# Graph convolutions on eight cores: the attention product h·hᵀ as nine products of rounded parts

## The chip, the cores and the metric

The kernel runs on all 8 cores of one Trainium2 chip. Each core handles 8 of the 64 graphs, and the cores exchange nothing. The time is the device time of the slowest core in microseconds (us). Three runs of the kernel before gave 364.6, 365.21 and 365.69 us.

## The reference, cut to what matters

The input is x of 64 x 128 x 384 and an adjacency matrix of 128 x 128 for each graph. Four layers follow one another, each with a residual: an attention with 12 heads, a graph convolution, a pair of graph convolutions, and another attention with 12 heads. Each layer starts from h = max(layernorm(x), 0). A convolution for one graph is:

```python
u = h @ h.T / sqrt(384)                      # 128 x 128: the attention product
delta = softmax(u) * adjacency
attn = delta / (sum(delta, axis=-1) + 1e-10)
hl, hs, hr = h @ Wl.T + bl, h @ Ws.T + bs, h @ Wr.T + br
ctx = (attn * upper) @ hl + diag(attn)[:, None] * hs + (attn * lower) @ hr
o = relu((ctx - mean(ctx)) / sqrt(var(ctx) + 1e-12) * gamma + beta)
```

There are three convolutions in a row for each graph (the second takes the first's result through a layernorm, the third the second's directly), so 24 convolutions on each core.

## The kernel before, in words

Every engine has one program written out by hand, and semaphores join them. The order of each program is the order of calls in `kernel.py`. The first attention fills steps 0 to 7, the convolutions steps 8 to 31 (c = 0 to 23, one graph each), the last attention steps 32 to 39.

Matrix products that need much precision are made from rounded parts. ScalarE writes a copy of a matrix rounded to the type fp32r (`..._high`), another engine subtracts it from the matrix for the rest (`..._low`, also fp32r), and TensorE adds three products: high by high, high by low, low by high (the helper `product`, lines 349 to 351). The other products are plain fp32 ones; in the trace each of those stands as two records on TensorE and two weight loads.

For convolution c, h of its graph (`hs`) is transposed by TensorE in three pieces of 128 x 128 into one bank (`transpose_g`, line 602, into `gT_bank`). ScalarE copies the bank twice (`keep_gT`): line 846 as fp32 into `gT`, which is a part of the tile `qT`, and line 847 rounded into `gT_high`, a part of the tile `odd_high`. GpSimd then subtracts the second from the first (`split_gT`, line 1003) into `gT_low`, a part of `odd_low`. The attention product u, also called Gram product here, is made from the fp32 copy: three fp32 matmuls of 128 x 128 by 128 columns (`gram`, line 612).

The three projections of h (left, right, own) are each three chunks of three products of 128 x 128 by 384 columns (`project`), 27 products for a step. VectorE adds their biases (line 1255). `mix` (lines 625 and 627) multiplies the masked attention with `left` and `right` in fp32, and VectorE adds the part of the diagonal (`mix_own`, line 1303), then normalises (lines 1309, 1317, 1325).

In TensorE's step c stand, in this order: the projections of c, the mix of c, the transpose of the weighted attention of c+1 (line 590), the transposes of h of c+3, and the Gram product of c+2. In VectorE's step c: the end of convolution c-1 (mix, mean, masks, centre, scale), `left` of c, the weighting of the attention of c+1 with `adj` (line 1273), the residual of c-1, `denom` and `denom_eps` (lines 1279 and 1285), `right` and `own` of c. In GpSimd's step c: the deviation of c-1 (lines 1008, 1011), the split of h of c+2 (line 1003), then splits of the weights that the next pass needs, in thirds (line 969).

Before the change TensorE waits for these signals around the transposed h: `gram` for ScalarE's fp32 copy (`gT_kept`), `transpose_g` for ScalarE's rounding of the graph before (`gT_rounded`, since then the bank is free), `project` for GpSimd's rest (`gT_split`).

Of the kernel before, what the change touches and what calls it, by code (L numbers as in the profile page):

```python
# [55 lines left out]
PARTS = 3  # L56


def build(nc, x_in, adj_in, consts_in, weights_in, vectors_in, out):
    with ExitStack() as ctx:  # L60
# [3 lines left out]
        def sem(name):  # L64
            return ctx.enter_context(nc.semaphore(name))
# [46 lines left out]
        def graphs(ap, count):  # L112
            return ap[:, 0:count * FEATURES].rearrange("p (g c n) -> p g c n", g=count, c=CHUNKS)

        gT_high, gT_low = graphs(odd_high, PARTS), graphs(odd_low, PARTS)
        odd_queries = qT[:, 1].rearrange("p c b n -> p (c b n)")
        gT = graphs(odd_queries, 2)
        left, right = (odd_queries[:, k * FEATURES:(k + 1) * FEATURES] for k in (2, 3))
        own = sb("own", [128, FEATURES])
        out_squares, in_squares = (probsT[:, m].rearrange("p g n -> p (g n)")[:, 0:FEATURES] for m in range(2))  # L120
# [33 lines left out]
            sem(s) for s in ("probsT_made", "probsT_kept_act", "probsT_kept_dve", "headsT_made", "headsT_rounded",  # L154
                             "headsT_kept"))
        y_made, res_made, y_kept = (sem(s) for s in ("y_made", "res_made", "y_kept"))
        gT_made, gT_kept, gT_rounded, gT_split, u_made, u_max_found, u_max_scaled, u_exp_done = (
            sem(s) for s in ("gT_made", "gT_kept", "gT_rounded", "gT_split", "u_made", "u_max_found", "u_max_scaled",
                             "u_exp_done"))
        left_made, left_kept, right_made, right_kept, own_made, own_kept = (  # L160
            sem(s) for s in ("left_made", "left_kept", "right_made", "right_kept", "own_made", "own_kept"))
# [184 lines left out]
        def _(pe):  # L346
# [101 lines left out]
            def scores(a):  # L448

                n = a // GROUP  # L450
                if a % GROUP == 0:

                    pe.wait_ge(q_kept, CHUNKS * n + CHUNKS)
                    wait_k(n, CHUNKS - 1)
                if a == GRAPHS:
                    for kept in (left_kept, right_kept, gT_rounded, attnT_kept):
                        pe.wait_ge(kept, CONVS)
                elif a > 0:
                    pe.wait_ge(scores_kept, CHUNKS * a)
                for m in range(CHUNKS):  # L460
                    for g in range(PER_CHUNK):
                        at = slice(g * HEAD, (g + 1) * HEAD)
                        mm = pe.matmul(score_bank[g][:, m * NODES:(m + 1) * NODES], qT[at, n % 2, m, a % GROUP],  # L463
                                       kT[at, n % 2, m, a % GROUP], start=True, stop=True,
                                       tile_position=(g * HEAD, 0))
                mm.then_inc(scores_made, 1)
# [117 lines left out]
            def transpose_attn(c):  # L584
                pe.wait_ge(e_adj_done, c + 1)
                if c > 1:
                    pe.wait_ge(attnT_kept, c)
                if c == CONVS - 1:
                    pe.wait_ge(gT_rounded, CONVS)
                pe.transpose(attnT_at(c), e_adj[:], ident).then_inc(attnT_made, 1)  # L590

            def transpose_g(c):
                if c < 2 * GRAPHS:
                    pe.wait_ge(h_made, normalised_conv(c) + 1)
                else:
                    wait_conv_done(pe, c - GRAPHS)
                if c == 0:
                    pe.wait_ge(scores_kept, CHUNKS * GRAPHS)
                else:
                    pe.wait_ge(gT_rounded, c)  # L600
                for k in range(CHUNKS):
                    mm = pe.transpose(gT_bank[:, k * 128:(k + 1) * 128], hs[:, c % GRAPHS, k * 128:(k + 1) * 128], ident)  # L602
                mm.then_inc(gT_made, 1)

            def gram(c):
                pe.wait_ge(gT_kept, c + 1)
                if c > 0:
                    pe.wait_ge(e_adj_done, c)
                if c == 1:
                    pe.wait_ge(attnT_kept, 1)  # L610
                for k in range(CHUNKS):
                    mm = pe.matmul(u_at, gT[:, c % 2, k], gT[:, c % 2, k], start=k == 0, stop=k == CHUNKS - 1)  # L612
                mm.then_inc(u_made, 1)

            def mix(c):
# [96 lines left out]
        def _(act):  # L712
# [127 lines left out]

            def keep_gT(c):
                act.wait_ge(gT_made, c + 1)
                if c > 1:

                    act.wait_ge(gT_split, c - 1)
                act.copy(flat(gT[:, c % 2]), gT_bank[:, 0:FEATURES]).then_inc(gT_kept, 1)
                act.copy(flat(gT_high[:, c % PARTS]), gT_bank[:, 0:FEATURES]).then_inc(gT_rounded, 1)  # L847

            def conv_exponentials(c):
# [79 lines left out]
        def _(pool):  # L929
# [59 lines left out]
            def attention_step(u, a):  # L989
                if a == GRAPHS - 3:  # L990
                    deviation_in_step(u - 1)
                if a == GRAPHS - 2:
                    split_gT(0)
                if a % GRAPHS + 1 < GRAPHS:
                    normalise_probs(a + 1)
                add_out_bias(a)
                if GRAPHS - 3 <= u < FIRST_CONV:
                    split_weight(SPLIT_IN_STEP[u])
                    deviation_in_step(u)

            def split_gT(c):
                pool.wait_ge(gT_rounded, c + 1)
                pool.tensor_tensor(flat(gT_low[:, c % PARTS]), flat(gT[:, c % 2]), flat(gT_high[:, c % PARTS]).bitcast(F32),  # L1003
                                   ALU.subtract).then_inc(gT_split, 1)

            def out_deviation(c):
                pool.wait_ge(o_squared, c + 1)
# [5 lines left out]
            def convolution_step(u, c):  # L1013
                if c > 0:
                    out_deviation(c - 1)
                else:
                    split_gT(1)
                if c + 2 < CONVS:
                    split_gT(c + 2)
                split_third(u - 1, 0)  # L1020
                split_third(u - 2, 2)
                split_third(u - 1, 1)
                deviation_in_step(u)
# [27 lines left out]
        def _(dve):  # L1051
# [157 lines left out]
            def attention_step(u, a):  # L1209
# [17 lines left out]
                    invert_sums(a + 1)  # L1227
                keep_probsT(a, 0)
                split_headsT(a - 1)
                if t + AHEAD < GRAPHS:  # L1230
                    invert_sums(a + 1)
                keep_probsT(a, 1)
# [24 lines left out]
            def split_attn(c):  # L1257

                dve.wait_ge(attnT_made, c + 1)
                dve.tensor_tensor(attn_leftT[:], attnT_at(c), later, ALU.mult)  # L1260
                dve.tensor_tensor_reduce(out=on_diagonal[:], in0=ident, in1=attnT_at(c), scale=1.0, scalar=0.0,
                                         op0=ALU.mult, op1=ALU.add, accum_out=diag[:, c % 2:c % 2 + 1]
                                         ).then_inc(diag_done, 1)
                dve.tensor_tensor(attn_rightT[:], attnT_at(c), earlier, ALU.mult).then_inc(attnT_kept, 1)

            def conv_max(c):
                dve.wait_ge(u_made, c + 1)
# [70 lines left out]
            def convolution_step(u, c):  # L1338
# [15 lines left out]
                    dve.wait_ge(vectors_loaded[pass_of_conv(c)], 16 * len(vectors_in[pass_of_conv(c)]))  # L1354
                keep_side(c, left, left_bank, BL, left_made, left_kept)
                if c == 0:
                    split_attn(0)
                    keep_side(c, right, right_bank, BR, right_made, right_kept)
                    conv_max(1)
                if not last:  # L1360
                    weigh_with_adj(c + 1)
                if c > 0:
                    keep_convolved(c - 1)
                if not last:
# [105 lines left out]
```

## Time and profile before

| | |
|---|---|
| median of three runs | 365.21 us (364.6 to 365.69) |
| the profiled execution's own time | 365.1 us |
| its span on the slowest core (core 7) | 363.0 us; the others 360.7 to 362.0 |
| busy share of the span | TensorE 95%, its weight loads 83%, VectorE 76%, ScalarE 59%, GpSimd 49% |
| chain of work that ended last | TensorE 70%, VectorE 15%, ScalarE 10% |
| granted TensorE clock | 1.00 in the mean of core 7 |
| Gram product, line 612 | 144 records of 128 columns (24 graphs, 3 chunks, 2 records) |

Busy time is the time in which an engine has an instruction in work. TensorE's matmuls overlap in the records, since an instruction's latency counts in its length: how far apart two starts are says more about cost than a record's length. Weight loads (PEld) run beside matmuls. A time in brackets at the end of a row of the timeline is how long the engine stood idle before it, and behind the arrow is what ended that.

### The profile page before, as it was taken

The numbers are of one execution on the slowest core, as the hardware profiler recorded it, in microseconds if no ns is written. First come the engines' busy times: TensorE is split into PE (matmuls) and PEld (weight loads), VectorE is DVE, ScalarE is ACT, GpSimd is POOL, SyncE is SP. The second block draws the span as 40 slices with busy tenths as digits, with TensorE's granted clock in tenths as the row PEclk, the third lists the DMA queues.
The fourth block names the chain that finished last, engine by engine and source line by source line (L and its number), as shares of the span: only waits on it lengthen the run. The fifth ranks groups of instructions, "written<-read, shape, count | busy, mean of one in ns | idle before, by whom it ended". The sixth has DMA issues, their size and how long they took to land.

```text
span 363.0 us, 7698 instructions; the slowest of 8 cores (360.7 to 363.0 us)
## 1 busy us (share of the span) xinstructions
PE 343.8 (95%) x2524; PEld 300.2 (83%) x2524; DVE 274.2 (76%) x1068; ACT 215.5 (59%) x724; POOL 177.4 (49%) x254
## 2 busy tenths in 40 slices
PE   4998999998889999999999999999999999999995
PEld 3887778886678899899989998998988787798784
DVE  4738789996577988777778776787873397899944
ACT  3556887998535255445654522654443478799941
POOL 2144344577963557644554541476521225267580
PEclk9999999999999999999999999999999999999999
DMA  7943500000240038040018022003002000000001
GB/s 192 243 123 85 157 0 3 3 2 2 67 132 0 1 64 79 35 129 4 0 26 149 2 68 64 3 1 108 2 0 67 0 3 1 2 24 24 35 33 67
DMA packets 13079, 18.12 MB, mean 50 GB/s; under 512 B 880, under 2 KB 13040, under 8 KB 13040
## 3 DMA queue, kind: packets, MB, share of 16 engines
q1 hardware_dynamic: 12896, 17.44, 19.8%
q8 instruction: 21, 0.34, 0.4%
q10 hardware_dynamic: 144, 0.20, 0.2%
q14 instruction: 18, 0.15, 0.1%
HBM read 16.06 MB, written 1.57 MB: 49 GB/s over the span
## 4 chain that ended last, share of the span: by engine, by line
PE 70%; DVE 15%; ACT 10%; issue 3%; DMA 1%; POOL 0%; SPq 0%; DVEq 0%
PE bank L349 16%; PE bank L351 15%; PE bank L350 15%; ACT probs L750 6%; PE bank L612 4%; PE bank L627 4%; DVE probs L1121 4%; PE bank L625 4%; ACT probsT L759 2%; PE bank L481 2%; PE bank L463 2%; PE bank L602 2%; DVE row_abs L1131 2%; DMA x<-x_in 1%; PE bank L671 1%
## 5 line engine op out<-in xcount | busy, mean ns | idle before, releaser
L349 PE MATMUL bank<-weights_high,odd_high 128*128 128x384 f32 x240 | 82.7, 344 | 0.0
L351 PE MATMUL bank<-weights_high,odd_low 128*128 128x384 f32 x240 | 80.6, 336 | 0.0
L350 PE MATMUL bank<-weights_low,odd_high 128*128 128x384 f32 x240 | 80.5, 335 | 0.0
L750 ACT ACTIVATE probs<-probs,neg_row_max 128x128 f32<-128x128 f32 x192 | 74.6, 398 | 6.3 <-DVE row_abs L1131 6.3
L985 POOL TENSOR_TENSOR probs<-probs,inv_kept 128x512 f32<-128x512 f32 x48 | 48.6, 1041 | 48.9 <-DVE inv_kept L1139 48.9
L859 ACT ACTIVATE probsT<-bank,o_sum 128x384 f32<-128x384 f32 x24 | 14.0, 583 | 72.1 <-DVE bank L1303 72.1
L1121 DVE CUSTOM_DVE_ANT_0 probs<-adj,bank 128x128 f32<-128x128 f32 x192 | 43.5, 281 | 6.6 <-PE bank L463 6.4
L349 PEld LDWEIGHTS bank<-weights_high,odd_high 128*128 128x128 f32 x240 | 45.2, 188 | 0.2 <-issue 0.2
L350 PEld LDWEIGHTS bank<-weights_low,odd_high 128*128 128x128 f32 x240 | 45.1, 188 | 0.0
L351 PEld LDWEIGHTS bank<-weights_high,odd_low 128*128 128x128 f32 x240 | 45.0, 188 | 0.0
L1008 POOL TENSOR_SCALAR o_var_eps<-o_squares,denom_eps 128x1 f32<-128x1 f32 x24 | 6.3, 265 | 66.4 <-ACT probsT L859 66.4
L750 ACT ACTIVATION_READ_ACCUMULATOR probs<-probs,neg_row_max 128x1 f32 x192 | 37.5, 196 | 0.0
L1131 DVE TENSOR_REDUCE row_abs<-probs 128x4 f32<-128x512 f32 x48 | 32.7, 683 | 1.3
L481 PE MATMUL bank<-consts,probs 128*128 128x128 f32 x192 | 28.0, 280 | 3.8 <-DVE probsT L1147 2.7
L942 POOL TENSOR_TENSOR rstd<-var_eps,minus_half 128x1 f32<-128x1 f32 x32 | 17.6, 549 | 27.0 <-DVE var_eps L1081 25.3
L481 PEld LDWEIGHTS bank<-consts,probs 128*128 128x128 f32 x192 | 20.6, 141 | 9.7 <-issue 8.5
L969 POOL TENSOR_TENSOR weights_low<-weights,weights_high 128x384 fp32r<-128x384 f32 x27 | 27.0, 1015 | 0.0
L1303 DVE SCALAR_TENSOR_TENSOR bank<-own,diag,bank 128x384 f32<-128x384 f32 x24 | 14.9, 623 | 15.1 <-PE bank L627 15.0
L1255 DVE TENSOR_TENSOR qT<-bank,vectors 128x384 f32<-128x384 f32 x48 | 26.3, 548 | 0.1
L759 ACT COPY probsT<-bank 128x512 f32<-128x512 f32 x38 | 21.1, 584 | 8.6 <-PE bank L481 8.6
L717 ACT ACTIVATE hs<-x,shift,rstd 128x384 f32<-128x384 f32 x32 | 22.1, 701 | 6.9 <-POOL shift L948 5.5
L1003 POOL TENSOR_TENSOR odd_low<-qT,odd_high 128x384 fp32r<-128x384 f32 x24 | 24.4, 1017 | 2.5 <-ACT odd_high L847 2.4
(106 smaller groups left out, 816.4 us busy)
## 6 DMA issues: line engine op xcount, KB each, us to landing
weights<-weight SPq DMA_DIRECT2D x17, 576.0 KB, 4.7
vectors<-vector SPq DMA_DIRECT2D x19, 192.0 KB, 7.8
x<-x_in SPq DMA_DIRECT2D x8, 192.0 KB, 7.4
y_out<-x SPq DMA_DIRECT2D x8, 192.0 KB, 1.9
adj<-adj_in SPq DMA_DIRECT2D x2, 256.0 KB, 10.2
consts<-consts_in ACTq DMA_DIRECT2D x1, 192.0 KB, 3.1
```

The costliest lines, as they stand in the source:

```text
L349: pe.matmul(to, left_high, right_high, start=c == 0, stop=False)
L350: pe.matmul(to, left_high, right_low, start=False, stop=False)
L351: return pe.matmul(to, left_low, right_high, start=False, stop=c == CHUNKS - 1)
L481: mm = pe.transpose(probsT_bank(a, m)[:, g * 128:(g + 1) * 128], probs[:, a % AHEAD, m * PER_CHUNK + g], ident)
L750: ins = act.activation(probs[:, a % AHEAD, h], probs[:, a % AHEAD, h], ACT.Exp, scale=-1.0, bias=neg_row_max[:, a % AHEAD, h:h + 1], accum ...
L759: act.copy(flat(probsT[:, m]), probsT_bank(a, m)[:, :]).then_inc(probsT_kept_act, 1)
L969: ins = pool.tensor_tensor(weights_low[:, s, k], weights[:, i % RAW, k], weights_high[:, s, k].bitcast(F32), ALU.subtract)
L985: pool.tensor_tensor(probs[:, a % AHEAD, at], probs[:, a % AHEAD, at], inv_kept[:, a % AHEAD, at].unsqueeze(2).to_broadcast([128, PER_CHUN ...
L1003: pool.tensor_tensor(flat(gT_low[:, c % PARTS]), flat(gT[:, c % 2]), flat(gT_high[:, c % PARTS]).bitcast(F32), ALU.subtract).then_inc(gT_s ...
L1121: ins = dve.tensor_tensor_reduce(out=probs[:, a % AHEAD, h], in0=adj[:, a % GRAPHS], in1=score_bank[g][:, m * NODES:(m + 1) * NODES], scal ...
L1131: dve.tensor_reduce(row_abs[:, a % AHEAD, at], probs[:, a % AHEAD, at], AX.X, ALU.max, apply_absolute_value=True).then_inc(abs_found, 1)
L1255: dve.tensor_tensor(to[:], from_bank[:, 0:FEATURES], vector(pass_of_conv(c), v), ALU.add).then_inc(kept, 1)
```

## The change

ScalarE no longer makes the fp32 copy of transposed h; it only rounds the bank into `gT_high`. The rest is made by VectorE, which reads the bank itself and subtracts `gT_high` from it; GpSimd's `split_gT` is gone. The Gram product is made from `gT_high` and `gT_low` with the helper `product`: three chunks of three fp32r matmuls of 128 columns. The signal `gT_kept` is gone: `gram`, `transpose_g` and the transpose of the last attention wait for `gT_split`, now VectorE's, in place of `gT_kept` and `gT_rounded`.

```diff
             def transpose_g(c):
...
-                    pe.wait_ge(gT_rounded, c)
+                    pe.wait_ge(gT_split, c)
...
             def gram(c):
-                pe.wait_ge(gT_kept, c + 1)
+                pe.wait_ge(gT_split, c + 1)
...
                 for k in range(CHUNKS):
-                    mm = pe.matmul(u_at, gT[:, c % 2, k], gT[:, c % 2, k], start=k == 0, stop=k == CHUNKS - 1)
+                    part_high, part_low = gT_high[:, c % PARTS, k], gT_low[:, c % PARTS, k]
+                    mm = product(u_at, part_high, part_low, part_high, part_low, k)
...
             def keep_gT(c):
                 act.wait_ge(gT_made, c + 1)
-                if c > 1:
-
-                    act.wait_ge(gT_split, c - 1)
-                act.copy(flat(gT[:, c % 2]), gT_bank[:, 0:FEATURES]).then_inc(gT_kept, 1)
                 act.copy(flat(gT_high[:, c % PARTS]), gT_bank[:, 0:FEATURES]).then_inc(gT_rounded, 1)
...
-            def split_gT(c):
-                pool.wait_ge(gT_rounded, c + 1)
-                pool.tensor_tensor(flat(gT_low[:, c % PARTS]), flat(gT[:, c % 2]), flat(gT_high[:, c % PARTS]).bitcast(F32),
-                                   ALU.subtract).then_inc(gT_split, 1)
-
...
+            def split_gT(c):
+                dve.wait_ge(gT_rounded, c + 1)
+                dve.tensor_tensor(flat(gT_low[:, c % PARTS]), gT_bank[:, 0:FEATURES],
+                                  flat(gT_high[:, c % PARTS]).bitcast(F32), ALU.subtract).then_inc(gT_split, 1)
+
...
                 keep_side(c, left, left_bank, BL, left_made, left_kept)
                 if c == 0:
+                    split_gT(1)
                     split_attn(0)
...
                 if not last:
                     weigh_with_adj(c + 1)
+                if c + 2 < CONVS:
+                    split_gT(c + 2)
                 if c > 0:
                     keep_convolved(c - 1)
```

On TensorE, the end of a convolution step before the change (line numbers are each kernel's own):

```order
L627 MATMUL bank<-qT,attn_rightT 128x384
L590 MATMUL bank<-consts,e_adj 128x128
L602 MATMUL bank<-consts,hs 128x128 x3
L612 MATMUL bank<-qT 128x128 x3
L349 MATMUL bank<-weights_high,odd_high 128x384
```

The same place after it:

```order
L627 MATMUL bank<-qT,attn_rightT 128x384
L589 MATMUL bank<-consts,e_adj 128x128
L601 MATMUL bank<-consts,hs 128x128 x3
L348 MATMUL bank<-odd_high 128x128
L349 MATMUL bank<-odd_low,odd_high 128x128
L350 MATMUL bank<-odd_high,odd_low 128x128
```

Nothing moved; the one row of three fp32 matmuls on `qT` became three rows of fp32r matmuls on `odd_high` and `odd_low`, and these three rows stand three times, once for each chunk.

On VectorE, a step of the first or last pass of convolutions before the change, from the centring of c-1 to `own` of c:

```order
L1317 SCALAR_TENSOR_TENSOR bank<-bank,o_mean,vectors 128x384
L1325 SCALAR_TENSOR_TENSOR bank<-bank,o_rstd,vectors 128x384
L1255 TENSOR_TENSOR qT<-bank,vectors 128x384
L1273 ISA e_adj,e_adj_sum<-adj,bank 128x128
L1273 ISA e_adj_sum 128x1
L1335 SCALAR_TENSOR_TENSOR x,x_sum<-bank,x 128x384
L1279 SCALAR_TENSOR_TENSOR denom<-e_sum,e_adj_sum 128x1
L1285 SCALAR_TENSOR_TENSOR denom_eps<-denom 128x1
L1255 TENSOR_TENSOR qT<-bank,vectors 128x384
L1255 TENSOR_TENSOR own<-bank,vectors 128x384
```

The same place after it:

```order
L1309 SCALAR_TENSOR_TENSOR bank<-bank,o_mean,vectors 128x384
L1317 SCALAR_TENSOR_TENSOR bank<-bank,o_rstd,vectors 128x384
L1242 TENSOR_TENSOR qT<-bank,vectors 128x384
L1265 ISA e_adj,e_adj_sum<-adj,bank 128x128
L1265 ISA e_adj_sum 128x1
L1255 TENSOR_TENSOR odd_low<-bank,odd_high 128x384
L1327 SCALAR_TENSOR_TENSOR x,x_sum<-bank,x 128x384
L1271 SCALAR_TENSOR_TENSOR denom<-e_sum,e_adj_sum 128x1
L1277 SCALAR_TENSOR_TENSOR denom_eps<-denom 128x1
L1242 TENSOR_TENSOR qT<-bank,vectors 128x384
L1242 TENSOR_TENSOR own<-bank,vectors 128x384
```

The subtraction that writes `odd_low` stands between the weighting with `adj` and the residual; `denom`, `right` (the second row that writes `qT`) and `own` come behind it.

On VectorE, the beginning of step 0 before the change, from the residual of the attention to `right`:

```order
L1164 TENSOR_TENSOR x<-bank,x 128x384
L1255 TENSOR_TENSOR qT<-bank,vectors 128x384
L1260 TENSOR_TENSOR attn_leftT<-bank,consts 128x128
L1261 ISA on_diagonal,diag<-consts,bank 128x128
L1264 TENSOR_TENSOR attn_rightT<-bank,consts 128x128
```

The same place after it:

```order
L1149 TENSOR_TENSOR x<-bank,x 128x384
L1242 TENSOR_TENSOR qT<-bank,vectors 128x384
L1255 TENSOR_TENSOR odd_low<-bank,odd_high 128x384
L1247 TENSOR_TENSOR attn_leftT<-bank,consts 128x128
L1248 ISA on_diagonal,diag<-consts,bank 128x128
```

The split of graph 1 stands ahead of the masks of the attention of graph 0, and `attn_rightT` follows behind them.

## Rows read from the trace of the kernel before

**Rows 1.** Windows over the convolutions: stretch, its length, busy time of each engine.

```profile
core 7: us, PE busy (x) PEld busy (x) DVE busy (x) ACT busy (x) POOL busy (x), PEclk, DMA share, GB/s
...
168.00:225.00 57.00, 57.00 (x330) 52.23 (x329) 43.75 (x137) 26.67 (x77) 26.17 (x42) 1.00 0.25 49
225.00:269.00 44.00, 44.00 (x256) 40.12 (x255) 35.24 (x117) 22.60 (x62) 24.57 (x44) 1.00 0.08 23
```

**Rows 2.** Timeline of TensorE, one step: start, length, line, tiles, count [idle before].

```profile
174.63 0.81 PE L625 MATMUL bank<-qT,attn_leftT 128*128 128x384 f32 x2
...
176.36 0.83 PE L612 MATMUL bank<-qT 128*128 128x128 f32 x6
176.95 0.42 PE L349 MATMUL bank<-weights_high,odd_high 128*128 128x384 f32 x1
...
181.74 0.81 PE L625 MATMUL bank<-qT,attn_leftT 128*128 128x384 f32 x2
```

**Rows 3.** Timeline of the weight loads, same step; 178.10 to 181.40 are 20 loads.

```profile
176.25 0.75 PEld L612 LDWEIGHTS bank<-qT 128*128 128x128 f32 x6
176.92 0.19 PEld L349 LDWEIGHTS bank<-weights_high,odd_high 128*128 128x128 f32 x1
177.03 0.19 PEld L350 LDWEIGHTS bank<-weights_low,odd_high 128*128 128x128 f32 x1
...
178.10 0.19 PEld L350 LDWEIGHTS bank<-weights_low,odd_high 128*128 128x128 f32 x1
...
181.40 0.19 PEld L351 LDWEIGHTS bank<-weights_high,odd_low 128*128 128x128 f32 x1
```

**Rows 4.** Timeline of the weight loads, products of 512 columns: first and last of 19.

```profile
22.35 0.19 PEld L351 LDWEIGHTS bank<-hT_high,weights_low 128*128 128x128 f32 x1
...
26.43 0.19 PEld L351 LDWEIGHTS bank<-hT_high,weights_low 128*128 128x128 f32 x1
```

**Rows 5.** Weight loads grouped by shape: count, busy us, mean ns, idle before.

```profile
L349 PEld LDWEIGHTS bank<-weights_high,odd_high 128*128 128x128 f32 x240 | 45.2, 188 | 0.2 <-issue 0.2
...
L495 PEld LDWEIGHTS bank<-probsT,values 128*32 128x32 f32 x384 | 9.4, 109 | 4.7 <-issue 4.7
```

**Rows 6.** Single lines: count, shortest/median/longest ns, first and last start.

```profile
L846 ACT COPY qT<-bank x24: 469/471/484, 91.2 to 255.7; 128x384 f32<-128x384 f32 x24
...
L1003 POOL TENSOR_TENSOR odd_low<-qT,odd_high x24: 994/1019/1023, 92.2 to 256.8; 128x384 fp32r<-128x384 f32 x24
...
L1151 DVE TENSOR_TENSOR headsT_low<-bank,headsT_high x15: 540/557/558, 56.9 to 354.5; 128x384 fp32r<-128x384 f32 x15
```

**Rows 7.** Timeline of GpSimd, VectorE and TensorE late in the same step.

```profile
178.58 1.02 POOL L1003 TENSOR_TENSOR odd_low<-qT,odd_high 128x384 fp32r<-128x384 f32 x1
...
179.57 1.99 POOL L969 TENSOR_TENSOR weights_low<-weights,weights_high 128x384 fp32r<-128x384 f32 x2
...
179.97 0.63 DVE L1279 SCALAR_TENSOR_TENSOR denom<-e_sum,e_adj_sum 128x1 f32<-128x1 f32 x1
...
180.64 0.93 DVE L1285 SCALAR_TENSOR_TENSOR denom_eps<-denom 128x1 f32<-128x1 f32 x1
181.49 0.55 DVE L1255 TENSOR_TENSOR qT<-bank,vectors 128x384 f32<-128x384 f32 x1
...
182.38 0.81 PE L627 MATMUL bank<-qT,attn_rightT 128*128 128x384 f32 x2
...
183.34 0.62 DVE L1303 SCALAR_TENSOR_TENSOR bank<-own,diag,bank 128x384 f32<-128x384 f32 x1 [0.77 <-PE bank L627]
```

**Rows 8.** `denom_eps` as a single line, columns as in rows 6.

```profile
L1285 DVE SCALAR_TENSOR_TENSOR denom_eps<-denom x24: 159/160/943, 104.2 to 265.8; 128x1 f32<-128x1 f32 x24
```

**Rows 9.** Timeline of TensorE in steps 0 and 1.

```profile
107.42 0.91 PE L612 MATMUL bank<-qT 128*128 128x128 f32 x6 [1.07 <-DVE attn_rightT L1264]
...
117.16 0.81 PE L625 MATMUL bank<-qT,attn_leftT 128*128 128x384 f32 x2
118.20 0.91 PE L627 MATMUL bank<-qT,attn_rightT 128*128 128x384 f32 x2 [0.23 <-DVE qT L1255]
```

More of the change, by code:

```diff
@@ L116, in build @@
         odd_queries = qT[:, 1].rearrange("p c b n -> p (c b n)")
-        gT = graphs(odd_queries, 2)
         left, right = (odd_queries[:, k * FEATURES:(k + 1) * FEATURES] for k in (2, 3))
@@ L156, in build @@
         y_made, res_made, y_kept = (sem(s) for s in ("y_made", "res_made", "y_kept"))
-        gT_made, gT_kept, gT_rounded, gT_split, u_made, u_max_found, u_max_scaled, u_exp_done = (
-            sem(s) for s in ("gT_made", "gT_kept", "gT_rounded", "gT_split", "u_made", "u_max_found", "u_max_scaled",
+        gT_made, gT_rounded, gT_split, u_made, u_max_found, u_max_scaled, u_exp_done = (
+            sem(s) for s in ("gT_made", "gT_rounded", "gT_split", "u_made", "u_max_found", "u_max_scaled",
                              "u_exp_done"))
@@ L455, in scores @@
                 if a == GRAPHS:
-                    for kept in (left_kept, right_kept, gT_rounded, attnT_kept):
+                    for kept in (left_kept, right_kept, gT_split, attnT_kept):
                         pe.wait_ge(kept, CONVS)
@@ L588, in transpose_attn @@
                 if c == CONVS - 1:
-                    pe.wait_ge(gT_rounded, CONVS)
+                    pe.wait_ge(gT_split, CONVS)
                 pe.transpose(attnT_at(c), e_adj[:], ident).then_inc(attnT_made, 1)
@@ L991, in attention_step @@
                     deviation_in_step(u - 1)
-                if a == GRAPHS - 2:
-                    split_gT(0)
                 if a % GRAPHS + 1 < GRAPHS:
@@ L1015, in convolution_step @@
                     out_deviation(c - 1)
[L1016 to L1019, printed above, removed]
                 split_third(u - 1, 0)
@@ L1229, in attention_step @@
                 split_headsT(a - 1)
+                if a == GRAPHS - 2:
+                    split_gT(0)
                 if t + AHEAD < GRAPHS:
```

## The prediction

> **What bounds the kernel now.** I read four views in this order. The windows first: through the 24 convolution steps, about 111 to 269 us, TensorE is busy for 57.00 of 57.00 and 44.00 of 44.00 us at a granted clock of 1.00, while VectorE, the next busiest, is at 43.75 of 57 [rows 1]. So in this stage TensorE alone sets the time, and whatever an edit adds to or takes from its stream counts in full. Then the timeline of TensorE over one step: the left mix starts at 174.63 and again at 181.74, so a step is 7.11 us, and the Gram product (line 612) is its stretch from 176.36 to 176.95 [rows 2]. The weight loads give its length better, one ahead of each matmul: six loads of the Gram product from 176.25 to the next product's load at 176.92, that is 0.67 us, 0.112 us each [rows 3]. Last, the timeline of VectorE in that step, for how late `right` and `own` are when the mix wants them [rows 7].
>
> The profiled execution took 365.1 us with a span of 363.0 (2.1 lie around it); the median of the runs shown is 365.21, so the two are the same time and I add to 365.1.
>
> **The Gram product.** Removed per graph: three fp32 matmuls, which the trace shows as six of 128 columns at 0.112 us = 0.67 us. Added: nine fp32r matmuls of 128 columns, each with its own load of 128 x 128 weights. The trace holds no fp32r matmul narrower than 384 columns, so I bound one from both sides. From below: loads of 384-column fp32r products follow one another by (181.40 - 178.10) / 19 = 0.174 us [rows 3], those of 512-column ones by (26.43 - 22.35) / 18 = 0.227 us [rows 4]; the line through both has 0.414 ns a column and gives 0.068 us at 128. From above: an fp32 product of 128 columns is two of the records at 0.112, 0.224 us, and a narrow fp32r one might run like that.
>
> Between them stands the load. A load of 128 x 32 takes 109 ns and one of 128 x 128 takes 188 ns [rows 5]; 79 ns for 96 columns is 0.82 ns a column, 105 ns for 128, the rest being latency that overlaps. In the wide products this hides under 0.174 us of matmul; under 0.068 us it can't. The first fp32r load after the Gram product starts at 176.92 and the next at 177.03 [rows 3], 0.11 later, the shortest distance of two fp32r loads in this step. So I take 0.112 us, the pace of the Gram product's present loads, the nearest row: same tile, same number of columns, same size of load. Nine make 1.01 us against 0.67: +0.336 us for a graph, and 24 x 0.336 = +8.1 us.
>
> The Trainium skill, page "TensorE: Matmul & The Clock Gate", section "Back-to-back issue gap", says that a stream of load and matmul pairs sustains about 81 ns a matmul at 128 columns. By it the Gram product would be 9 x 0.081 = 0.73 us, and the sum over 24 graphs +1.4 us in place of +8.1. The trace does not agree so far: its 128-column streams on the full array go at 0.112, and they are fp32.
>
> **ScalarE and GpSimd.** Gone are 24 copies of 0.47 us (line 846) and 24 subtractions of 1.02 us (line 1003) [rows 6]. Neither engine ends a wait of TensorE in a steady step, so 11.3 and 24.5 us of busy time are worth nothing by themselves. They have one side effect that helps VectorE. `denom` and `denom_eps`, two 128x1 operations on operands in SBUF, take 0.63 and 0.93 us at 179.97 and 180.64 while GpSimd splits weights from 179.57 to 181.56 [rows 7]; the second takes 160 ns in the median and 943 at worst [rows 8]. GpSimd's split of the weights stood behind line 1003 at 178.58; without it, it ends about 1.0 earlier, near 180.5, just when VectorE gets to `denom`. Then some 1.1 us of stretching go in such a step.
>
> **VectorE.** Added are 24 subtractions of 128 x 384 from a bank, 0.557 us each by the like operation of line 1151 [rows 6]. In a steady step one stands behind the weighting with `adj`, ahead of `denom` and so ahead of `right`. In the step shown `right` ends at 181.49 + 0.55 = 182.04 and the mix reads it at 182.38 [rows 7]: 0.34 us to spare, less than 0.557. But TensorE's step is now 0.336 longer, and in just these steps the stretched `denom` and `denom_eps` shrink; VectorE's wait of 0.77 us for the mix at 183.34 [rows 7] also shows that its own loop is shorter than a step. So I put nothing for the steady steps. The cover is the longer Gram product: if that stays at 0.67 us, up to 0.557 - 0.34 = 0.22 us shows in the tight steps (10 of 24 by the stretched operation), 2 us in all.
>
> In step 0 there is no cover. TensorE waits there 1.07 us for `attn_rightT` before the second Gram product, at 107.42 [rows 9], and the split of graph 1 now stands ahead of it on VectorE: +0.5 us. The same wait swallows the first Gram product's +0.336. Behind it two splits more lie on VectorE before the mix of step 1, which already starts at 118.20 instead of 117.16 + 0.64 = 117.80 [rows 9], 0.4 late; against 0.67 us of longer Gram products I put its wait up by 0.2. The later short waits for `right` (some 0.2 together) go. Queued behind the new waits: on VectorE `denom`, `right`, `own` stand behind the wait for ScalarE's rounding, which ends nearly half a microsecond sooner without the copy; on TensorE the next transpose and Gram product wait for VectorE's split in place of ScalarE's copies, but in a steady step it is done near 180.5, some 2.5 us before the transpose, which follows the mix of 182.38.
>
> **The sum.** 8.1 - 0.34 + 0.5 + 0.2 - 0.2 = +8.2 us: 365.1 + 8.2 = 373.3 us.
>
> **Rivals.**
>
> Loads hide behind one another (not slower). Place: the nine loads of each Gram product. If a load can run while the one before is still in use, a product goes at the lower bound of 0.068 us: 9 x 0.068 = 0.61, -0.06 a graph, -1.4 us, plus about 0.7 for the steps 0 and 1: 364.4. The balance is at 0.67 / 9 = 0.075 us a product. For it: the wide products follow at 0.174, close to their columns alone. Against: no load of 128 columns in the trace is followed by the next in under 0.11 us in a full-array stream. The pace in the skill's section above is this rival half way, 365.1 + 1.4 + 0.7 = 367.2. Chance of all of it 0.14.
>
> Narrow fp32r runs as fp32. At 0.224 us a product the Gram product is 2.02 us, +1.34 a graph, +32: 397. For it: the operands lie in memory in four bytes like fp32 ones, and no row shows a narrow one. Against: the compiled program holds one matmul for each narrow product and not two as for fp32, and between 512 and 384 columns the time falls with the columns. Chance 0.10.
>
> VectorE becomes the bound. If the stretching by GpSimd stays where it is and the split also delays the mix, 0.2 us in ten tight steps, and 1 us more in the first four steps, where the moments fill VectorE: +3 on top of the forecast, 376. For it: the 0.34 us. Against: the 0.77 us. Chance 0.08.
>
> The forecast, 0.66, has its own range: at 0.105 us a product (the load alone) 24 x (0.945 - 0.672) + 0.1 = +6.7 in all, at 0.120 (the load, and the 15 ns by which a 384-column product exceeds its columns on the line above) +9.9, so 372 to 375; with VectorE's 0.2 us in some steps, 376. 0.02 is left for what I don't see.
>
> **How the numbers follow.** The time is the forecast's, 373.3. The range holds the forecast, VectorE's case and the upper part of the hidden loads: 367 to 378, leaving out the fp32 case and the lower part of the first rival. About 0.3% (1.1 us) is what runs of this kernel can tell from none. Faster: 0.06, from the hidden loads at 0.068 or under; within it: 0.05, from the same up to 0.075; slower: the rest, 0.89.
>
> **What would show it.** Right: nine loads of the Gram product 0.11 us apart, TensorE steps of 7.44 us all through the stage, still without idle time there, a wait of about 1.07 + 0.5 - 0.34 = 1.2 us before the second Gram product, and `denom_eps` near 160 ns in most steps. Wrong: loads 0.07 or 0.22 us apart; a TensorE wait for `right` in steady steps, with VectorE's wait for the mix gone; or a transpose that waits for VectorE's split. The forecast stands or falls with the pace of nine loads.

## The result and the profile after

The changed kernel takes 373.01 us in the median of 4 runs (372.4 to 373.47), the kernel before 365.04 in 4 runs (364.6 to 365.69). The ratio is 1.0218, with a 95% interval of 1.0200 to 1.0236: 2.2% slower, +7.97 us. The forecast was 373.3. Three runs of the experiments below fell in a state in which cores of one die show a lower granted clock (e5 at 409.42 and 408.36 us, e9 at 398.17); the ratios leave them out.

The page of the kernel after first: the span of its slowest core, then busy time of TensorE, its weight loads, VectorE, ScalarE and GpSimd, with the share of the span and the number of instructions.

```profile
span 371.2 us, 7795 instructions; the slowest of 8 cores (369.4 to 371.2 us)
PE 351.9 (95%) x2596; PEld 308.7 (83%) x2596; DVE 273.7 (74%) x1092; ACT 207.8 (56%) x700; POOL 154.1 (42%) x230
```

The same window as [rows 1], its first line:

```profile
168.00:225.00 57.00, 57.00 (x336) 52.34 (x335) 40.39 (x138) 22.98 (x65) 18.55 (x35) 1.00 0.15 44
```

TensorE is still busy for all of the 57 us at a granted clock of 1.00. VectorE, which was given work, is busy for 40.39 us against 43.75 before, and GpSimd for 18.55 against 26.17 (the window holds 7.6 of the longer steps, where it held 8.0). So each engine that was relieved or loaded had room, and the one without room became slower.

The timeline of TensorE and of its weight loads over one step shows where, against [rows 2] and [rows 3]:

```profile
178.38 0.81 PE L625 MATMUL bank<-qT,attn_leftT 128*128 128x384 f32 x2
...
180.00 0.19 PEld L348 LDWEIGHTS bank<-odd_high 128*128 128x128 f32 x1
180.11 0.19 PEld L349 LDWEIGHTS bank<-odd_low,odd_high 128*128 128x128 f32 x1
...
180.89 0.19 PEld L350 LDWEIGHTS bank<-odd_high,odd_low 128*128 128x128 f32 x1
181.00 0.19 PEld L348 LDWEIGHTS bank<-weights_high,odd_high 128*128 128x128 f32 x1
...
185.84 0.81 PE L625 MATMUL bank<-qT,attn_leftT 128*128 128x384 f32 x2
```

From left mix to left mix it is 7.46 us (7.11 before). The nine loads of the Gram product go from 180.00 to 181.00, where the load of the next projection follows: 0.111 us each, and the six fp32 loads took 0.67 in all. None of TensorE's rows in between shows idle time.

To place the difference, the stage is cut at the starts of the mix with `right` (line 627) on each core; the table has medians over the 8 cores, in us:

| stretch | before | after | split alone (e1) | products alone (e2) |
|---|---|---|---|---|
| transposes of graph 0 to the right mix of step 0 | 21.42 | 22.12 | 21.48 | 21.72 |
| right mix of step 0 to that of step 3 | 21.93 | 22.91 | 22.62 | 22.50 |
| step 3 to step 21, 18 steps | 127.92 | 134.16 | 127.91 | 134.16 |
| step 21 to step 23 | 20.66 | 21.02 | 20.67 | 21.02 |
| right mix of step 23 to the end | 81.77 | 81.74 | 81.75 | 81.86 |

The differences of after add up to 0.70 + 0.98 + 6.24 + 0.36 - 0.03 = +8.25. The table leaves out the time ahead of graph 0's transposes, where the change does nothing: 87.0 to 89.3 us on the cores of before, 87.4 to 89.7 after. With that spread, and each being the time of its own slowest core, the profiled executions differ by 373.04 - 365.1 = 7.94. A steady step is 134.16 / 18 = 7.453 against 7.107: +0.346, and 24 of them are 8.3.

### The profile page after: what moved, and what is told of

The parts are those of the page before. It is cut to its first block, busy times and chain, and to the rows that moved or that the text cites. A ratio compares the mean times of both kernels' runs of the same rounds, so it can differ in the third digit from the quotient of the medians.

```text
span 371.2 us, 7795 instructions; the slowest of 8 cores (369.4 to 371.2 us)
## 1 busy us (share of the span) xinstructions
PE 351.9 (95%) x2596; PEld 308.7 (83%) x2596; DVE 273.7 (74%) x1092; ACT 207.8 (56%) x700; POOL 154.1 (42%) x230
## 2 busy tenths in 40 slices
DMA packets 13079, 18.12 MB, mean 49 GB/s; under 512 B 880, under 2 KB 13040, under 8 KB 13040
## 4 chain that ended last, share of the span: by engine, by line
PE 71%; DVE 13%; ACT 10%; issue 3%; DMA 2%; POOL 0%; SPq 0%; DVEq 0%
PE bank L348 19%; PE bank L350 18%; PE bank L349 18%; ACT probs L750 5%; PE bank L627 4%; DVE probs L1106 4%; PE bank L625 4%; ACT probsT L759 2%; PE bank L480 2%; PE bank L462 2%; PE bank L601 2%; DVE row_abs L1116 2%; DMA x<-x_in 2%; PE bank L494 1%; DVE x L1149 1%
## 5 line engine op out<-in xcount | busy, mean ns | idle before, releaser
L1242 DVE TENSOR_TENSOR own<-bank,vectors 128x384 f32<-128x384 f32 x24 | 13.3, 556 | 16.5 <-PE bank L350 16.4
```

The source lines that it names most:

```text
L1242: dve.tensor_tensor(to[:], from_bank[:, 0:FEATURES], vector(pass_of_conv(c), v), ALU.add).then_inc(kept, 1)
```

## Experiments

The theory: the whole change is nine loads at 0.11 us in place of six records of 0.112, in a stage where TensorE has no idle time; the rest (split on VectorE, relief of ScalarE and GpSimd) nearly cancels. The main rival: VectorE's split makes `right` or the transposes late. Inside the theory one question stayed open, whether the 0.11 us is the load of 128 columns of weights or the 128 columns that the product streams. The kernel before took 364.81, 364.87 and 364.8 us beside the three sets (e1 to e4, e5 and e6, e7 to e9).

### e1: the split on VectorE, the fp32 Gram product kept

```
 def gram(c):                       # against the kernel after
-    pe.wait_ge(gT_split, c + 1)
+    pe.wait_ge(gT_kept, c + 1)
...
-        part_high, part_low = gT_high[:, c % PARTS, k], gT_low[:, c % PARTS, k]
-        mm = product(u_at, part_high, part_low, part_high, part_low, k)
+        mm = pe.matmul(u_at, gT[:, c % 2, k], gT[:, c % 2, k], start=k == 0, stop=k == CHUNKS - 1)
...
+act.copy(flat(gT[:, c % 2]), gT_bank[:, 0:FEATURES]).then_inc(gT_kept, 1)     # in keep_gT
```

> One part alone: VectorE makes the low parts from the bank, but ScalarE still makes the fp32 copy and the Gram product stays in fp32. Theory (the Gram product carries the whole change, and the move to VectorE costs only what shows in the first steps): steady TensorE steps of 7.11 us as before, up to 0.5 us more in step 0 and 0.5 in steps 1 to 3, 365.0 to 366.0 us. Rival (VectorE's subtraction costs part of the 8 us): steps of 7.2 us and more with a wait for right, 367 us or more.

Measured: 365.37 us, ratio 1.0023 (1.0005 to 1.0041). The table has a steady step at 127.91 / 18 = 7.106, the same as before, so VectorE's 24 splits cost nothing there, although here the longer Gram product does not cover them. In none of the 24 steps is `denom_eps` stretched any more:

```profile
L1278 DVE SCALAR_TENSOR_TENSOR denom_eps<-denom x24: 158/159/161, 102.2 to 265.5; 128x1 f32<-128x1 f32 x24
```

What the splits cost lies in the first steps. The timeline of TensorE, the second Gram product and the mix of step 1, against [rows 9] (in brackets the idle time ahead and what ended it):

```profile
106.49 0.91 PE L612 MATMUL bank<-qT 128*128 128x128 f32 x6 [1.13 <-DVE attn_rightT L1252]
118.07 0.91 PE L627 MATMUL bank<-qT,attn_rightT 128*128 128x384 f32 x2 [0.79 <-DVE qT L1243]
```

The wait for `right` in step 1 is 0.79 and was 0.23. The table's first two rows have it as 0.06 + 0.69 = +0.75.

### e2: the nine products, split and copy where they were

```
 def gram(c):                       # against the kernel before
-    pe.wait_ge(gT_kept, c + 1)
+    pe.wait_ge(gT_split, c + 1)
...
-        mm = pe.matmul(u_at, gT[:, c % 2, k], gT[:, c % 2, k], start=k == 0, stop=k == CHUNKS - 1)
+        part_high, part_low = gT_high[:, c % PARTS, k], gT_low[:, c % PARTS, k]
+        mm = product(u_at, part_high, part_low, part_high, part_low, k)
```

> The other part alone: nine fp32r products, with ScalarE's fp32 copy and GpSimd's subtraction kept as before. Theory: steps of 7.45 us, a Gram product of 1.00 us, 372.3 to 373.2 us, with denom_eps stretched as before but hidden. Rival (the moved subtraction costs part): 371 us or less. Rival (the freed ScalarE and GpSimd gave something back): 374 us or more.

Measured: 372.18 us, ratio 1.0208 (1.0193 to 1.0224), 0.1 us under the theory's range. One step on the timeline of TensorE:

```profile
176.52 0.81 PE L626 MATMUL bank<-qT,attn_leftT 128*128 128x384 f32 x2
183.97 0.81 PE L626 MATMUL bank<-qT,attn_leftT 128*128 128x384 f32 x2
```

The step of 7.45 is that of the kernel after. The nine products are the change; they alone cost 372.18 - 364.81 = 7.4 us of its 8.0. The split and the two removed operations are worth the remaining 0.6; e1 has +0.56 by its runs and +0.75 by the table.

### e3 and e4: the load or the columns

```
 def gram(c):                       # e3, against the kernel after: 64 moving columns
-        mm = product(u_at, part_high, part_low, part_high, part_low, k)
+        mm = product(u_at[:, 0:64], part_high, part_low, part_high[:, 0:64], part_low[:, 0:64], k)

 def gram(c):                       # e4, against the kernel after: 64 columns of weights
-        mm = product(u_at, part_high, part_low, part_high, part_low, k)
+        mm = product(u_at[0:64], part_high[:, 0:64], part_low[:, 0:64], part_high, part_low, k)
```

> The changed kernel, with each of the nine products of the Gram product cut to 64 of 128 columns (the other half of u is left out). If the weight load sets the pace: loads still 0.11 us apart, step 7.45, 373 us. If the columns set it (0.87 ns a column): 0.056 us apart, 9 x 0.056 x 24 = 12 us less, 361 us. If a fixed time for each matmul sets it: 373 us, as for the load.

> The changed kernel, with each of the nine products' weights cut to 128 x 64 (half of the rows of u is left out), the 128 columns kept. If the weight load sets the pace: the load falls to about 53 ns and the columns bind, about 0.068 us apart, a Gram product of 0.61 us, 0.40 x 24 = 9.5 us less, 363.5 us. If the columns or a fixed time for each matmul set it: 0.11 us apart, 373 us.

Measured: e3 373.38 us, ratio 1.0239 (1.0224 to 1.0254); e4 362.81 us, ratio 0.9951 (0.9935 to 0.9966). The timeline of e3, first the product with half the columns, then the loads at its first and ninth place:

```profile
180.41 0.28 PE L348 MATMUL bank<-odd_high 128*128 128x64 f32 x1
...
180.38 0.19 PEld L348 LDWEIGHTS bank<-odd_high 128*128 128x128 f32 x1
...
181.28 0.19 PEld L350 LDWEIGHTS bank<-odd_high,odd_low 128*128 128x128 f32 x1
```

Eight distances from 180.38 to 181.28 are 0.1125 us each: half the columns change next to nothing. The same of e4, where the weights are half as wide and the columns all there, the second and the ninth load:

```profile
182.62 0.30 PE L348 MATMUL bank<-odd_high 128*64 128x128 f32 x1
...
182.70 0.14 PEld L349 LDWEIGHTS bank<-odd_low,odd_high 128*64 128x64 f32 x1
...
183.13 0.13 PEld L350 LDWEIGHTS bank<-odd_high,odd_low 128*64 128x64 f32 x1
```

Seven distances are 0.43 us, 0.061 each. So the load sets the pace of a 128-column product, and its 128 columns by themselves take at most 0.061. A fixed time for each matmul falls too: e4 has as many of them. By the median steady step (7.42 in e3, 7.007 in e4) the pace is 0.109 and 0.064 us: the part of a step outside the Gram product is 7.107 - 0.672 = 6.435 by the kernel before, and the rest is divided by nine; the kernel after has (7.453 - 6.435) / 9 = 0.113 by it.

### e5: the same nine products in six matmuls

```
 def gram(c):                       # against the kernel after; odd_high and odd_low are halves of one tile
-        mm = product(u_at, part_high, part_low, part_high, part_low, k)
+        at = (c % PARTS * CHUNKS + k) * 128
+        pe.matmul(u_pair, part_high, odd_parts[:, :, at:at + 128], start=k == 0, stop=False)
+        mm = pe.matmul(u_at, part_low, part_high, start=False, stop=k == CHUNKS - 1)
 def conv_max(c):
-    dve.tensor_reduce(neg_max[:], u_at, AX.X, ALU.max, negate=True).then_inc(u_max_found, 1)
+    dve.tensor_copy(u_second[:], u_bank[:, NODES:2 * NODES]).then_inc(u_second_kept, 1)
+    dve.wait_ge(u_second_kept, c + 1)
+    dve.tensor_tensor_reduce(out=u_at, in0=u_second[:], in1=u_at, scale=1.0, scalar=-LARGEST,
+                             op0=ALU.add, op1=ALU.max, accum_out=neg_max[:]).then_inc(u_max_found, 1)
```

The high part is loaded once for both of its products, which lie side by side as 256 columns.

> The changed kernel with six matmuls for a Gram product in place of nine: high by [high, low] as one matmul of 256 columns, then low by high; the columns are the same in number, the loads three fewer. VectorE copies the second half out of the bank and adds it while it finds the maximum (some 0.4 us more for a step, against 1.1 us to spare). If the load sets the pace of the narrow ones: 3 x 0.121 + 3 x 0.112 = 0.70 us, step 7.14, 365.6 us. If the columns set it: 1.00 us, 373 us. If a fixed time for each matmul sets it: 6 x 0.112 = 0.67 us, 365 us.

Measured: 365.98 us, ratio 1.0027 (1.0017 to 1.0038). The columns that stream are those of the kernel after, three loads (and matmuls) of the nine are gone, and with them all but 1.1 us of the change's 8.0 (365.98 to 364.87 beside it). It is 0.4 above the 365.6 forecast by the load, far from the 373 by the columns; from the 365 by a fixed time for each matmul it is as near, and there e4 decides. Two of the three pairs on the timeline of TensorE:

```profile
183.94 0.36 PE L614 MATMUL bank<-odd_parts 128*128 128x256 f32 x1
184.14 0.23 PE L615 MATMUL bank<-odd_parts 128*128 128x128 f32 x1
184.20 0.33 PE L614 MATMUL bank<-odd_parts 128*128 128x256 f32 x1
```

From its steady step of 7.127 a pair takes (7.127 - 6.435) / 3 = 0.231 us, about two loads: the 128 extra columns of the wide one cost next to nothing beside them.

### e6: work given back to GpSimd

```
 def extra(c):                      # against the kernel after; called where split_gT(c) stood on GpSimd
+    pool.wait_ge(gT_rounded, c + 1)
+    pool.tensor_tensor(flat(gT[:, c % 2]), flat(gT[:, c % 2]), flat(gT[:, c % 2]), ALU.subtract)
```

> The changed kernel with a subtraction of 128 x 384 on GpSimd where split_gT was (its result is not used), so that GpSimd's later work stands where it stood before. Theory (the longer Gram product covers VectorE): denom and denom_eps are stretched again in some ten steps, right has less to spare, but steps stay at 7.45 and the time at 373 us. Rival (the relief of VectorE was needed): 375 us or more, with TensorE waiting for right.

Measured: 373.16 us, ratio 1.0235 (1.0222 to 1.0249). `denom_eps` as a single line (shortest, median and longest ns), first of the kernel after, against [rows 8]:

```profile
L1277 DVE SCALAR_TENSOR_TENSOR denom_eps<-denom x24: 158/160/163, 103.5 to 273.7; 128x1 f32<-128x1 f32 x24
```

and of this experiment:

```profile
L1286 DVE SCALAR_TENSOR_TENSOR denom_eps<-denom x24: 158/160/936, 103.5 to 273.9; 128x1 f32<-128x1 f32 x24
```

The stretching is back in part: in 4 of the 24 steps, where the kernel before has it in 9. The stand-in is shorter than `split_gT` was (0.83 us for 1.02) and has no turn for graph 0, so e6 is not all of the old load on GpSimd. The time stays within the noise, and 18 steps take 134.38 against 134.16. These 0.22 us are lost at one right mix, the only one of the stretch that follows on a `denom` and a `denom_eps` both stretched; its load waits for `right`:

```profile
251.59 0.57 DVE L1280 SCALAR_TENSOR_TENSOR denom<-e_sum,e_adj_sum 128x1 f32<-128x1 f32 x1
252.20 0.94 DVE L1286 SCALAR_TENSOR_TENSOR denom_eps<-denom 128x1 f32<-128x1 f32 x1
...
253.66 0.30 PEld L628 LDWEIGHTS bank<-qT,attn_rightT 128*128 128x128 f32 x2 [0.58 <-DVE qT L1251]
```

Under the longer Gram product VectorE had room for the split and one stretched operation, but not quite for the split and both. What a stretched `denom` would do beside a short Gram product and VectorE's split was not tried.

### e7: the kernel before with VectorE's first steps in another order

The wait of 1.07 us in [rows 9] is in the kernel before, and one of 1.13 in the kernel after. Here `split_attn(0)` moves ahead, the denominator of step 0 behind it, and `right` of steps 1 to 3 comes before the convolved rows.

```
-        attention_rows(0)                                  # against the kernel before
+        weigh_with_adj(0)
...
-    split_attn(0)                                          # in convolution step 0
...
+    if 0 < c < 4:
+        keep_side(c, right, right_bank, BR, right_made, right_kept)
...
-    if c > 0:
+    if c > 3:
         keep_side(c, right, right_bank, BR, right_made, right_kept)
...
+split_attn(0)                                              # after the last attention step
 split_headsT(GRAPHS - 1)
 keep_y(GRAPHS - 2)
+find_denominator(0)
+square_denominator(0)
```

> The kernel before, with VectorE's order changed in steps 0 to 3 alone: the masks of graph 0 stand ahead of the residual, of denom and of left, and right stands ahead of the residual in steps 1 to 3. Theory (TensorE's waits there are waits for VectorE's order, not for its amount of work): the 1.07 us before the second Gram product go and the short waits for right in steps 1 to 3 too, 363.4 to 364.0 us. Rival (VectorE is full there): the wait comes back in steps 1 and 2, 364.6 to 365.2 us.

Measured: 362.95 us, ratio 0.9959 (0.9947 to 0.9970); the time falls below the expected 363.4 to 364.0. The timeline of TensorE, second Gram product and the right mixes of steps 1 and 2:

```profile
106.89 0.83 PE L612 MATMUL bank<-qT 128*128 128x128 f32 x6
117.22 0.81 PE L627 MATMUL bank<-qT,attn_rightT 128*128 128x384 f32 x2
124.32 0.81 PE L627 MATMUL bank<-qT,attn_rightT 128*128 128x384 f32 x2
```

No brackets are left: both waits of [rows 9] are gone, and the step is 7.10 from the first. The table's first two stretches become 20.11 and 21.32 us.

### e8: three matmuls in place of nine

```
 def gram(c):                       # against the kernel after
-        part_high, part_low = gT_high[:, c % PARTS, k], gT_low[:, c % PARTS, k]
-        mm = product(u_at, part_high, part_low, part_high, part_low, k)
-    mm.then_inc(u_made, 1)
+        at = (c % PARTS * CHUNKS + k) * 128
+        mm = pe.matmul(u_pair, gT_high[:, c % PARTS, k], odd_parts[:, :, at:at + 128], start=k == 0,
+                       stop=k == CHUNKS - 1)
+    mm.then_inc(u_pair_made, 1)
+def fold(c):
+    pe.wait_ge(u_second_kept, c + 1)
...
+    pe.matmul(turned_at(c), u_second[:], ident_rounded[:], start=True, stop=True).then_inc(u_made, 1)
...
+act.copy(u_second[:], u_bank[:, NODES:2 * NODES]).then_inc(u_second_kept, 1)               # keep_second
+dve.tensor_tensor(u_sum[:], u_at, u_second[:].bitcast(F32), ALU.add).then_inc(u_summed, 1)  # sum_parts
...
+dve.tensor_tensor_reduce(out=u_at, in0=u_sum[:], in1=turned_at(c), scale=1.0, scalar=-LARGEST,
+                         op0=ALU.add, op1=ALU.max, accum_out=neg_max[:]).then_inc(u_max_found, 1)
```

Low times high is the transpose of high times low. So only three wide matmuls are left, ScalarE rounds the second half of their result to SBUF, one more matmul turns it, and VectorE adds the parts. VectorE's centring of c-1 also moves ahead of the maximum of c+1.

> The changed kernel with three matmuls of 256 columns (high by [high, low]) and one of 128 for a Gram product: low by high is the transpose of high by low, so ScalarE rounds the second half out of the bank, one fp32r matmul with the identity turns it, and VectorE adds the parts (some 0.5 us more for a step). If the load sets the pace of narrow products: 3 x 0.121 + 0.112 = 0.475 us in place of 1.00 (fp32 before: 0.67), steps of 6.9 us, 0.2 x 24 = 4.7 us less than before and 0.5 more in step 0, 360.8 us. Rival (VectorE becomes the bound with what it is given to add): steps of 7.1 us with TensorE waiting for right or for the masks, 364 us or more.

Measured: 361.61 us, ratio 0.9906 (0.9891 to 0.9921): 11.4 us below the kernel after and 3.2 below the one before. The timeline of TensorE:

```profile
172.98 0.81 PE L644 MATMUL bank<-qT,attn_leftT 128*128 128x384 f32 x2
179.92 0.81 PE L644 MATMUL bank<-qT,attn_leftT 128*128 128x384 f32 x2
...
181.56 0.61 PE L622 MATMUL bank<-odd_parts 128*128 128x256 f32 x3
183.60 0.22 PE L632 MATMUL bank<-ident_rounded,u_second 128*128 128x128 f32 x1
```

The step is 6.94 us in the median, so the three wide products and the turning one take 6.94 - 6.435 = 0.505, less than the six fp32 records of before (0.672). Five of the 18 steady steps take 7.00 to 7.06, 0.4 us in all, and there the rival has a part in it: the load for the right mix waits for VectorE's `right`.

```profile
138.76 0.30 PEld L646 LDWEIGHTS bank<-qT,attn_rightT 128*128 128x128 f32 x2 [0.50 <-DVE qT L1273]
```

It is the fastest of the kernels here, together with the next.

### e9: e8 with the order of e7

The edit is e7's on e8, with `split_gT(1)` moved ahead as well.

> The three wide matmuls together with VectorE's order of the reordered kernel before in steps 0 to 3. Theory: both gains add, 360.8 - 1.5 = 359.3 us. Rival (in steps 1 to 3 VectorE is full with the moments and the sums of parts): no better than the three wide matmuls alone, 360.8 us.

Measured: 361.44 us, ratio 0.9895 (0.9876 to 0.9915). The two gains were expected to add up to 359.3; they did not, and the rival's 360.8 is nearer. Ahead of the first right mix 1.36 us are gained against e8 (19.92 for 21.28), and 0.73 of them are lost in the next three steps (22.63 for 21.90). The rival put that loss on VectorE; TensorE's row in step 1 says otherwise, first of e8, then of e9:

```profile
113.50 0.31 PE L632 MATMUL bank<-ident_rounded,u_second 128*128 128x128 f32 x1 [0.50 <-ACT u_second L872]
113.43 0.30 PE L632 MATMUL bank<-ident_rounded,u_second 128*128 128x128 f32 x1 [1.04 <-ACT u_second L872]
```

The wait for ScalarE's rounding has grown by 0.54 us, most of the loss. An order that was free for one kernel met a product here that needs ScalarE between two matmuls. With 1.5 us expected between the two and 0.2 measured (361.61 to 361.44), e9 can't be told from e8.

## Why the prediction was right, and where it was not

**The bound.** TensorE alone sets the steady steps: shown, but for the one step of e6. e1 and e6 change VectorE's and GpSimd's work and leave the other steady steps where they were, e2 changes TensorE's alone and gives nearly the whole time.

**The pace of nine loads.** Forecast 0.112 us a product, measured 0.111 in the rows and 0.113 by the steady step; +0.336 a graph forecast, +0.346 measured. The choice between the bounds 0.068 and 0.224 fell on the load, and e3 and e4 show that the reason was right and not only the number: the pace stays when the columns are halved and falls to 0.061 to 0.064 when the weights are. The rival in which loads hide behind one another and the one in which narrow fp32r runs as fp32 fall with these rows.

By the Trainium skill, page "TensorE: Matmul & The Clock Gate", section "Back-to-back issue gap", pairs of load and matmul at 128 columns would go at about 81 ns; this case's traces do not agree, they have 111 to 113 with 128 x 128 weights in fp32r. The same page's section "LDWEIGHTS (loading the stationary operand)" gives a load its columns divided by 1.2, in ns; an estimate by it is 107 at 128 columns and 53 at 64. The trace agrees at 128, where the steps of e3 give 109; at 64 the 61 to 64 of e4 are above it.

**Step 0.** Forecast: the wait before the second Gram product swallows the first one's +0.336, the split adds 0.5, and the wait becomes 1.2 us. GpSimd and VectorE ahead of the wait, first in the kernel before:

```profile
101.46 2.66 POOL L959 TENSOR_TENSOR weights_low<-weights,weights_high 128x1152 fp32r<-128x1152 f32 x1
101.84 2.29 DVE L1279 SCALAR_TENSOR_TENSOR denom<-e_sum,e_adj_sum 128x1 f32<-128x1 f32 x1
```

The same in the kernel after, with the wait itself:

```profile
100.81 2.66 POOL L955 TENSOR_TENSOR weights_low<-weights,weights_high 128x1152 fp32r<-128x1152 f32 x1 [1.08 <-ACT weights_high L729]
102.14 1.35 DVE L1271 SCALAR_TENSOR_TENSOR denom<-e_sum,e_adj_sum 128x1 f32<-128x1 f32 x1
...
105.07 0.56 DVE L1136 TENSOR_TENSOR headsT_low<-bank,headsT_high 128x384 fp32r<-128x384 f32 x1 [0.43 <-ACT headsT_high L763]
...
106.48 0.55 DVE L1255 TENSOR_TENSOR odd_low<-bank,odd_high 128x384 fp32r<-128x384 f32 x1
...
107.77 0.30 PE L348 MATMUL bank<-odd_high 128*128 128x128 f32 x1 [1.13 <-DVE attn_rightT L1251]
```

The wait is 1.13, and the second Gram product starts 0.40 us later after the first transposes than before (18.52 for 18.12, medians of the cores), for 0.5 forecast. But its making is another. In the kernel before `denom` takes 2.29 us at this place; here 1.35 (both end with GpSimd's subtraction beside them, within 0.02), so VectorE is 0.94 earlier, and then it waits 0.43 for `headsT_high`, which it did not before. That hides nearly all of the split: in e1, with it alone, the wait grows by only 0.06 (1.07 to 1.13). And since VectorE now waits for ScalarE, which follows TensorE's own products, the longer first Gram product is no longer swallowed. In e2, where VectorE does not wait there, it is: the wait falls to 0.69 to 0.73 on the cores. So the two small terms, -0.34 and +0.5, were both wrong for the kernel after, and that their sum, +0.16, is near the measured +0.06 is luck.

**Step 1.** Forecast: the wait for `right` up by 0.2. Measured, the start of the left mix and of the right one:

```profile
118.19 0.81 PE L625 MATMUL bank<-qT,attn_leftT 128*128 128x384 f32 x2
119.30 0.91 PE L627 MATMUL bank<-qT,attn_rightT 128*128 128x384 f32 x2 [0.30 <-DVE qT L1242]
```

119.30 - (118.19 + 0.64) = 0.47 late, 0.40 before: +0.07. This term was too large by about 0.13, and both of its parts were. In e1, without the longer Gram products, the two splits add 0.56 to the wait (0.79 for 0.23), not twice 0.557; with them 0.49 of that is gone, not 0.67. For the case of short Gram products the prediction had about 0.7 us for steps 0 and 1; e1 shows 0.75 up to step 3, but with 0.06 of it in step 0, where 0.5 was put. The later short waits for `right` go for the most part: the steps up to the right mixes of steps 2 and 3 are 0.12 and 0.10 us over a steady step before (medians of the cores), 0.08 and 0.00 after, -0.14 for the forecast -0.2.

**The cover in the steady steps.** Here the prediction erred in a term that did not enter its sum: if the Gram product stayed at 0.67 us, up to 0.22 us would show in each of ten tight steps, 2 us in all (the trace has 9 such steps, not 10). e1 keeps it at 0.67, and nothing shows. The 0.34 us to spare in [rows 7] was read from a step in which `denom` and `denom_eps` were stretched, and the same edit takes that stretching away; the prediction had this relief (some 1.1 us) two paragraphs earlier and did not set it against the 0.22. What both cost together shows in the one step of e6. In the kernel after the late part of a step reads, against [rows 7]:

```profile
182.33 2.00 POOL L965 TENSOR_TENSOR weights_low<-weights,weights_high 128x384 fp32r<-128x384 f32 x2
...
183.60 0.55 DVE L1255 TENSOR_TENSOR odd_low<-bank,odd_high 128x384 fp32r<-128x384 f32 x1
184.07 0.27 DVE L1271 SCALAR_TENSOR_TENSOR denom<-e_sum,e_adj_sum 128x1 f32<-128x1 f32 x1
...
184.37 0.16 DVE L1277 SCALAR_TENSOR_TENSOR denom_eps<-denom 128x1 f32<-128x1 f32 x1
184.47 0.56 DVE L1242 TENSOR_TENSOR qT<-bank,vectors 128x384 f32<-128x384 f32 x1
...
186.48 0.81 PE L627 MATMUL bank<-qT,attn_rightT 128*128 128x384 f32 x2
187.43 0.62 DVE L1295 SCALAR_TENSOR_TENSOR bank<-own,diag,bank 128x384 f32<-128x384 f32 x1 [0.77 <-PE bank L627]
```

GpSimd's split ends at 184.33, `denom_eps` starts at 184.37 and takes 0.16. `right` ends at 185.03 and is read at 186.48: 1.45 us to spare with the split in it, where 0.34 were left without. VectorE's wait of 0.77 for the mix is still there (its loss was to be the sign of the rival in which VectorE becomes the bound), and none of the steady steps waits for `right` or for the split.

## What to carry to other kernels

A matmul that needs its own 128 columns of weights costs about 0.11 us here whether it streams 64 columns or 128, so count loads before columns when a product is cut into parts: two products with the same weights belong side by side in one wider matmul (nine, six and three of them cost 1.02, 0.69 and, with the turning matmul, 0.50 us in the median step). In a stage where one engine has no idle time, work taken off the others is worth nothing by itself, and where a term rests on an engine's slack, read that slack with the edit's own relief in it. A reordering that pays in one version is to be measured again in the next, as e9 shows.

## What the hardware showed beside that

- 128 columns of fp32r streamed behind a half-wide load follow one another by 0.061 to 0.064 us (e4), less than the 0.068 that the line through 384 and 512 columns gives; so that line was no bound from below for them.
- A load of half the columns sets a pace of 0.061 to 0.064 us and a full one 0.109 (e3), so the load goes with its columns, down to 0.061 at the most; whether the 0.061 is still the load or already the columns streamed isn't settled by these runs.
- `denom`, one value a partition, took from 0.27 to 2.29 us in the rows above, and `denom_eps` 0.16 or 0.94, and the long values stand beside long operations of GpSimd. The work returned to GpSimd brought the 0.94 back in a step (e6), while the splits and bias additions of 128 x 384, which read a bank, stayed at 0.55 to 0.56 in all of the rows above.
